# Adjacency loop of a graph block: banks cleared by one column, degrees from a column of ones, counts turned in three parts, the adapter's up weights folded into the first convolution

**Profile.** The page is one execution under the profiler, slowest core; times in us unless marked ns, Lnnn a source line. Parts: engine busy times, 40 slices in busy tenths (PEclk is TensorE's granted clock), DMA queues, the critical chain, the costliest instruction groups (busy, mean ns, idle before and its releaser), DMA issues.

```text
span 3152.2 us, 36868 instructions
## 1 busy us (share of the span) xinstructions
PE 2822.7 (90%) x13650; PEld 1740.0 (55%) x13651; DVE 1087.6 (35%) x2229; ACT 542.4 (17%) x924; POOL 383.2 (12%) x291
## 2 busy tenths in 40 slices
PE   7899999999999999998889999999998599999970
PEld 5667585555554444444455565555555477777750
DVE  6666413200036665543331238107322301000006
ACT  0111110311112333330110114003102111111111
POOL 0000000000004666671000000000000000000012
PEclk8576799999999999999899979999999799999995
DMA  2000201110100000002001220000003331122234
GB/s 70 1 1 1 51 11 25 47 35 30 30 25 1 1 1 1 1 1 69 15 25 37 78 45 25 5 0 15 15 0 128 142 155 65 35 111 114 115 116 141
DMA packets 30173, 140.69 MB, mean 45 GB/s; under 512 B 7748, under 2 KB 12351, under 8 KB 27215
## 3 DMA queue, kind: packets, MB, share of 16 engines
q1 hardware_dynamic: 18592, 88.61, 7.8%
q0 software_dynamic: 11488, 50.84, 5.6%
HBM read 115.32 MB, written 25.66 MB: 45 GB/s over the span
## 4 chain that ended last, share of the span: by engine, by line
PE 80%; DVE 10%; issue 5%; ACT 2%; DVEq 1%; POOL 1%; DMA 1%; ACTq 0%; POOLq 0%; SPq 0%
PE job_banks L536 36%; PE job_banks L982 8%; PE job_banks L993 8%; PE job_banks L793 4%; PE job_banks L827 4%; PE unit_bank L844 4%; PE job_banks L679 3%; PE unit_bank L548 1%; PE job_banks L674 1%; PE job_banks L728 1%; PE job_banks L579 1%; DVE R L1525 1%; PE unit_bank L626 1%; PE job_banks L831 1%; PE unit_bank L898 1%
## 5 line engine op out<-in xcount | busy, mean ns | idle before, releaser
L536 PE MATMUL job_banks<-F,weights 128*128 128x416 f32 (+1 forms) x2244 | 806.0, 520 | 20.6 <-DVE F L1486 5.0
L536 PEld LDWEIGHTS job_banks<-F,weights 128*128 128x128 f32 x2244 | 428.1, 192 | 386.7 <-issue 383.8
L536 PE MATMUL job_banks<-R,hstage 125*128 125x417 f32 (+1 forms) x720 | 253.4, 513 | 3.9 <-DVE hstage L1656 3.9
L1525 DVE TENSOR_REDUCE R<-job_banks 125x1 f32<-125x417 f32 x360 | 194.1, 586 | 147.0 <-PE job_banks L793 146.2
L679 PE MATMUL job_banks<-hstage 125*128 125x100 bf16 x2160 | 180.2, 263 | 27.0 <-DVE hstage L1407 25.0
L536 PEld LDWEIGHTS job_banks<-R,hstage 125*128 125x128 f32 x720 | 135.5, 189 | 119.0 <-issue 119.0
L679 PEld LDWEIGHTS job_banks<-hstage 125*128 125x128 bf16 x2160 | 154.2, 130 | 78.7 <-DVE hstage L1407 66.7
L793 PE MATMUL job_banks<-R,F 64*125 64x417 f32 x720 | 167.7, 542 | 23.5 <-DVE R L1558 11.1
L982 PE MATMUL job_banks<-kstage,R 128*128 128x128 f32 x1344 | 158.7, 281 | 8.8 <-issue 7.7
L982 PEld LDWEIGHTS job_banks<-kstage,R 128*128 128x128 f32 x1344 | 157.9, 198 | 13.7 <-issue 9.5
L827 PE MATMUL job_banks<-F,R 64*125 64x417 f32 x720 | 157.6, 514 | 1.3 <-DVE R L1525 1.3
(11 more groups left out here) (323 smaller groups left out, 3014.8 us busy)
## 6 DMA issues: line engine op xcount, KB each, us to landing
R<-in_down SPq DMA_DIRECT2D x4, 3072.0 KB, 11.1
R<-in_up SPq DMA_DIRECT2D x4, 3072.0 KB, 18.4
F<-in_down SPq DMA_DIRECT2D x4, 3072.0 KB, 11.2
F<-in_up SPq DMA_DIRECT2D x4, 3072.0 KB, 17.9
y_dram<-ystage POOLq DMA_DIRECT2D x24, 384.0 KB, 2.6
weights<-in_wqkv SPq DMA_DIRECT2D x18, 384.0 KB, 3.1
R<-in_gat_wt POOLq DMA_DIRECT2D x1, 4608.0 KB, 14.8
weights<-in_gat_w SPq DMA_DIRECT2D x12, 384.0 KB, 3.0
```

The costliest lines, as they stand in the source:

```text
L536: mm = nc.tensor.matmul(jp[s][0:m, c, 0:n], lhs(s, k), rhs(k, at, n), start=(k == 0), stop=(k == kts - 1))
L1525: V.tensor_reduce(peaks[:, t, h, c:c + 1], banks[0:TL, bank + h, 0:CW], AX.X, ALU.max).then_inc(S["turn_used"], 1)
```

**Timings so far.**

- time, median of 3: 3143.13 us
- the profiled execution's own time: 3153.85 us
- its span in the profile: 3152.2 us
- mean granted TensorE clock: 0.92 of full speed
- matmuls of the adjacency loop (line 679): 2160, that is 108 turns of 20

**Task.**

```python
def _gcn(x, W, b, row, col, ew):
    x = x @ W
    n = x.shape[0]
    deg = jax.ops.segment_sum(ew, col, num_segments=n) + 1.0
    dinv = jax.lax.rsqrt(deg)
    norm = dinv[row] * ew * dinv[col]
    agg = jax.ops.segment_sum(norm[:, None] * x[row], col, num_segments=n)
    return agg + (dinv * dinv)[:, None] * x + b
h = jax.nn.relu(x @ Wd + bd) @ Wu + bu + x        # adapter: 768 -> 24 -> 768
h = jax.nn.relu(_gcn(h, W1, b1, row, col, edge_weight))   # 768 -> 256
h = _gcn(h, W2, b2, row, col, edge_weight)                # 256 -> 768
```

**Modification.**

1. The three clearing matmuls of a set write one column each instead of 512.
2. Column 1250 of the source one-hots is 1.0 instead of 0.0, so row 125 of the last product block holds each destination's sums over all edges; `take_weights` takes 126 rows; the degree of a tile is one matmul (126 rows, one column) instead of ten. The added 1.0 of the degree is a bias of the square root.
3. The counts of a tile are turned in three parts behind three buckets; the rows of x are turned behind other buckets, and their statistics come earlier, two tiles a bucket.
4. Behind buckets 7 and 8 TensorE turns the adapter's up weights and multiplies them, with the up bias as a 25th row, by the convolution's W1: `folded` (25x256, three copies at partitions 0, 32, 64). The six up jobs, and VectorE's additions to `f0`, are gone. The convolution's product of a tile is six matmuls on `f0` and a seventh with `spread` (the adapter's 24 activations and a row of ones) against `folded`.
5. The adapter's down product is written to one bank, in three partition groups, by chunks of 500, 375 and 375 nodes.

```diff
+SPREAD = [(0, 4), (4, 3), (7, 3)]
+ROWS_AFTER = (10, 14, 15, 20, 24, 25, 30, 35, 40, 45)
+FOLD_AFTER = (7, 8)
 def counts_turned_after(n):
-    return n // 5 - 1 if n % 5 == 1 and n > 5 else None
+    return divmod(n - 6, 5) if n > 5 and n % 5 in (1, 2, 3) else None
 def row_turned_after(n):
-    return (n - 17) // 3 if n >= 17 and (n - 17) % 3 == 0 and n <= 44 else None
+    return ROWS_AFTER.index(n) if n in ROWS_AFTER else None
...
-            def turn_counts(t):
+            def turn_counts(t, group):
+                g, n = GROUPS[group]
                 pe.wait_ge(S["n_taken"], 5 * (t + 1))
-                for g, n in GROUPS:
-                    bank = side_bank()
-                    if g == GROUPS[2][0]:
-                        pe.wait_ge(S["w_taken"], 5 * (t + 1))
-                        for k in range(TT):
-                            nc.tensor.matmul(bank[0:TL, 2 * P:2 * P + 1], r10[:, k, tok(t)], ones[0:TL, 0:1], start=(k == 0),
-                                             stop=(k == TT - 1))
-                    for j in range(n):
-                        tr = nc.tensor.transpose(bank[0:TL, j * P:j * P + TL], sides[:, t % 2, g + j, :], ident[0:TL, 0:TL])
-                    tr.then_inc(S["side_done"], 1)
+                bank = side_bank()
+                if group == 2:
+                    pe.wait_ge(S["w_taken"], 5 * (t + 1))
+                    nc.tensor.matmul(bank[0:TL, 2 * P:2 * P + 1], R[0:TL + 1, (TT - 1) * N + t * TL:(TT - 1) * N + (t + 1) * TL],
+                                     ident[0:TL + 1, TL:TL + 1], start=True, stop=True)
+                for j in range(n):
+                    tr = nc.tensor.transpose(bank[0:TL, j * P:j * P + TL], sides[:, t % 2, g + j, :], ident[0:TL, 0:TL])
+                tr.then_inc(S["side_done"], 1)
+            def turn_up_weights():
+                pe.wait_ge(S["wu_in"], 64)
+                bank = side_bank()
+                for k in range(KD):
+                    tr = nc.tensor.transpose(bank[:, k * BOT:(k + 1) * BOT], wu_rows[:, k * P:(k + 1) * P], ident[0:BOT, 0:BOT])
+                tr.then_inc(S["side_done"], 1)
+            def fold_up_weights():
+                pe.wait_ge(S["gcn_w_in"], 64)
+                pe.wait_ge(S["side_used"], side[0])
+                pe.wait_ge(S["up_bias_in"], 1)
+                bank = side_bank()
+                for k in range(KD):
+                    for c in range(3):
+                        mm = nc.tensor.matmul(bank[32 * c:32 * c + BOT + 1, 0:GH], wu_feat[:, k, :], w1_part[k // 4][:, k % 4, :],
+                                              start=(k == 0), stop=(k == KD - 1))
+                mm.then_inc(S["side_done"], 1)
...
                 for c in range(3):
-                    nc.tensor.matmul(jp[b % 2][:, c, :], zrow[:, 0:P], zrow, start=True, stop=False, skip_group_check=True)
+                    nc.tensor.matmul(jp[b % 2][:, c, 0:1], zrow[:, 0:P], zrow[:, 0:1], start=True, stop=False, skip_group_check=True)
...
-            turn_counts(TT - 1)
+            for group in range(3):
+                turn_counts(TT - 1, group)
             pe.wait_ge(S["side_used"], side[0])
-            pe.wait_ge(S["n_taken"], BUCKETS)
-            pe.wait_ge(S["w_taken"], BUCKETS)
-
-            pe.wait_ge(S["small_in"], 64)
-            job(lambda s, k: wd[:, k, :], KD, on(f0), m=BOT, weights=False)
-            E.wait_all_out()
-            pe.wait_ge(S["wu_in"], 16)
-            for m in range(KD):
-                job(lambda s, k: hs[1][0:BOT, bass.ts(m, P)], 1, lambda k, at, n: hs[0][0:BOT, bass.ds(at, n)],
-                    weights=False)
-            E.wait_all_out()
+            pe.wait_ge(S["small_in"], 64)
+            for k in range(KD):
+                for c, (g, n) in enumerate(SPREAD):
+                    mm = nc.tensor.matmul(up[0][32 * c:32 * c + BOT, 0:n * TL], wd[:, k, :], f0[:, k, g * TL:(g + n) * TL],
+                                          start=(k == 0), stop=(k == KD - 1))
+            mm.then_inc(S["spread_done"], 1)
+            pe.wait_ge(S["w_taken"], BUCKETS)
...
                 for k in range(KD):
-                    mm = nc.tensor.matmul(bank[0:TL, 0:GH], f1[:, k, tok(t)], w1_part[k // 4][:, k % 4, :], start=(k == 0),
-                                          stop=(k == KD - 1))
-                mm.then_inc(S["tile_done"], 1)
+                    nc.tensor.matmul(bank[0:TL, 0:GH], f0[:, k, tok(t)], w1_part[k // 4][:, k % 4, :], start=(k == 0), stop=False)
+                if t == 0:
+                    pe.wait_ge(S["spread_out"], 3)
+                c = [g <= t < g + n for g, n in SPREAD].index(True)
+                mine = slice(32 * c, 32 * c + BOT + 1)
+                at = (t - SPREAD[c][0]) * TL
+                nc.tensor.matmul(bank[0:TL, 0:GH], spread[mine, at:at + TL], folded[mine, :], start=False, stop=True).then_inc(
+                    S["tile_done"], 1)
...
-                V.memset(hot_src[s][:, N:N + 4], 0.0)
+                V.memset(hot_src[s][:, N + 1:N + 4], 0.0)
+                V.memset(hot_src[s][:, N:N + 1], 1.0)
...
-                V.tensor_reduce(r10[:, :, b * PER:(b + 1) * PER], w_side[b % 2], AX.X, ALU.add).then_inc(S["w_taken"], 1)
+                V.tensor_reduce(r10x[:, :, b * PER:(b + 1) * PER], w_side[b % 2], AX.X, ALU.add).then_inc(S["w_taken"], 1)
...
-            for m in range(KD):
-                take(lambda s, bank, at, n: V.scalar_tensor_tensor(f1[:, m, bass.ds(at, n)], bank, col("bu", m),
-                                                                   f0[:, m, bass.ds(at, n)], ALU.add, ALU.add))
```

More of the change, by code:

```diff
@@ L75 @@
             "gat_w1": (6, 6), "gat_w2": (6, 6), "m_w1": (3, 6)}
+ROWS_AFTER = (10, 14, 15, 20, 24, 25, 30, 35, 40, 45)
+FOLD_AFTER = (7, 8)
 def counts_turned_after(n):
-    return n // 5 - 1 if n % 5 == 1 and n > 5 else None
+    return divmod(n - 6, 5) if n > 5 and n % 5 in (1, 2, 3) else None
 def row_turned_after(n):
-    return (n - 17) // 3 if n >= 17 and (n - 17) % 3 == 0 and n <= 44 else None
+    return ROWS_AFTER.index(n) if n in ROWS_AFTER else None
 def turns_after(n):
-    return sum(3 * (counts_turned_after(i) is not None) + 2 * (row_turned_after(i) is not None) for i in range(n))
+    return sum((counts_turned_after(i) is not None) + 2 * (i in ROWS_AFTER) + (i in FOLD_AFTER) for i in range(n))
 class Tally:
@@ L144 @@
 PLAN = {"rows": (TT, 0),
-        "adapter": (7, 0), "pair": (2, 0), "pairs3": (6, 0), "pairs3_back": (6, 18),
+        "pair": (2, 0), "pairs3": (6, 0), "pairs3_back": (6, 18),
         "r_in": (4, 0), "r_o1": (4, 4), "r_o2": (2, 0), "logits": (1, 0), "masks": (2, 0), "qk": (12, 0),
@@ L236, in build @@
                  "pair_hot1", "pair_used0", "pair_used1", "set_done", "w_taken", "n_taken", "side_done", "side_used",
-                 "row_normal", "diagonal_in", "deg_done", "deg_ready", "deg_root", "root_inverted", "gcn_w_in", "gcn_w2_in",
-                 "tile_done", "tile_used", "g_summed", "g_rows",
+                 "row_normal", "diagonal_in", "deg_root", "root_inverted", "gcn_w_in", "gcn_w2_in",
+                 "tile_done", "tile_used", "up_bias_in", "spread_done", "spread_out", "spread_set", "g_summed", "g_rows",
                  "c_ready", "c_saved", "c_back", "x_done", "x_saved", "x_back", "var_ready", "root_ready", "row_ready",
@@ L262, in build @@
         r10 = R[0:TL, :].rearrange("p (t n) -> p t n", t=TT)
+        r10x = R[0:TL + 1, :].rearrange("p (t n) -> p t n", t=TT)
         rk = R[:, 0:KD * N].rearrange("p (k n) -> p k n", k=KD)
@@ L305, in build @@
         ones = piece(16)
+        bd3 = piece(2)
         banks = ctx.enter_context(nc.psum_tensor("job_banks", [P, 6, 512], F32))
@@ L389, in build @@
         sets = [jp[s].rearrange("p b c -> p (b c)")[:, 0:TT * WIDE].rearrange("p (k c) -> p k c", k=TT) for s in range(2)]
-        w_side = [s[0:TL, :, PER:4 * PER].rearrange("p k (q d) -> p k d q", q=3) for s in sets]
+        w_side = [s[0:TL + 1, :, PER:4 * PER].rearrange("p k (q d) -> p k d q", q=3) for s in sets]
+        wu_rows = TC[0:BOT, TT * N // 2:TT * N // 2 + D]
+        spread = TC[0:96, TT * N // 2 + D:TT * N // 2 + D + 4 * TL]
+        wu_feat = Y[:, 3 * D:3 * D + KD * (BOT + 1)].rearrange("p (k m) -> p k m", k=KD)
+        folded = kst[0:96, 856:856 + GH]
         b1_row = kst[0:TL, GH:2 * GH]
@@ L449, in _ @@
                 sp.dma_start(dst, A[name]).then_inc(S["small_in"], 16)
+            sp.dma_start(wu_rows, A["wu"]).then_inc(S["wu_in"], 16)
+            for c in range(3):
+                sp.dma_start(bd3[32 * c:32 * c + BOT, :], A["cols"][0:BOT, COL["bd"]:COL["bd"] + 2]).then_inc(S["wu_in"], 16)
             for m in range(2):
@@ L453, in _ @@
                 sp.dma_start(w1_part[1][:, :, m * P:(m + 1) * P], w[:, 4:KD, :]).then_inc(S["gcn_w_in"], 16)
-            sp.wait_ge(S["side_done"], turns_after(45))
+            sp.wait_ge(S["side_done"], turns_after(46))
             for m in range(KD):
@@ L457, in _ @@
```

(89 more changed lines are left out.)

**Forecast.** The prediction took the loop as bound by TensorE and VectorE handing two buffers to and fro, with side work between. Loop 42, last degrees 3 and adapter and convolution 20 us sum to 65 us, so 3078 us; range 3056 to 3102.

**After the run.** New time over old: 0.9732, so faster.

The changed kernel takes 3062.99 us (3061.17 to 3065.58, 4 runs) where the kernel before, run beside it, takes 3146.11 us (3142.03 to 3155.39): a ratio of 0.9732, with a 95% interval of 0.9708 to 0.9757. That is 83 us less. The forecast was 3078 us, 65 us less.

The account below looks back on a forecast made before the run.

Parts of the forecast that it names:

- One-column clears uncover VectorE: Adjacency loop: removing the 1.44 us clearing uncovers VectorE, whose one-hots were ready some 0.4 us earlier.
- Degrees and turnings are on the path: Adjacency loop: degrees cost 2.34 us nine times; turnings, once split, fit in TensorE's waits.
- The 5 to 8 us kept for turnings that don't fit: Adjacency loop: 5 to 8 us set against the gain for turnings that don't fit after all.
- A turn's exchange stays at about 2.1 us: Adjacency loop: exchange about 2.1 us a turn, 5.5 us a bucket, 275 us for a loop of about 337.
- The fold costs 13 us: Adjacency loop: 36 passes as wide as the convolution's, 9 us at full, up to 17 at half clock, say 13.
- The adapter's down product stays at 14.6 us: Behind the loop: the down job has as many columns as before and stays at about 14.6 us.
- The six up jobs go, with their waits: Behind the loop: the six up jobs, 23.4 us with 1.6 of waits around them, go.
- the last degrees save 3 us: Behind the loop: the last tile's degrees save about 3 us.
- The seventh matmul costs 4.5 us: Convolution's product: the seventh matmul adds 20 passes to 120, near 4.5 us.
- the clock, which fewer columns might leave at its lower level: Rival, convolutions and following stage: half speed for some 70 us of work gives back 70 us, about 3150 us.

**Why the prediction was right in its direction and range, and where it was short.**

The change made the kernel 83 us faster (ratio 0.9732); 65 us were forecast, with 3056 to 3102 us as the range. The main cause is the adjacency loop, 330.4 us before and 263.5 us after in the profiles. VectorE had the next one-hots ready while TensorE was still clearing banks, taking degrees and turning counts; the change took that work off TensorE or cut it into pieces that fit in its waits, and the granted clock in the loop rose from 0.66 to 0.84 with it.

The timelines show where. Count from the first matmul of a turn to the first of the next. The 58 steps inside a bucket took 1.98 us on average and take 1.83 us now, 9 us in all. The 49 steps from one bucket to the next took 4.34 us and take 3.18 us, 57 us in all. The nine of these that held a tile's counts and degrees took 8.8 us on average; a step with a part of the counts takes 2.8 us now, with the degree or without (the two steps that also hold the fold's work left out). One of the nine, 6.9 us long, before the change:

```profile
165.66 1.30 PE L679 MATMUL job_banks<-hstage 125*128 125x100 bf16 x20 [0.53 <-DVE hstage L1407]
...
167.05 1.14 PE L629 MATMUL unit_bank<-ident,F 125*125 125x125 f32 x8
168.43 2.34 PE L626 MATMUL unit_bank<-small,R 125*125 125x1 f32 x20 [0.24 <-ACT TC L1019]
170.63 0.59 PE L629 MATMUL unit_bank<-ident,F 125*125 125x125 f32 x2
171.15 1.46 PE L674 MATMUL job_banks<-kstage 1*128 1x512 bf16 x3
172.54 1.85 PE L679 MATMUL job_banks<-hstage 125*128 125x100 bf16 x20
```

The forecast's steps, one by one:

- **One-column clears uncover VectorE and save about 0.4 us a bucket.** Right. With this one edit on the kernel before, the time fell from 3148.86 to 3132.04 us and the loop by 19.2 us, 0.38 us for each of 50 buckets, though the clears had been busy 60.7 us.
- **Degrees and turnings are on the path, and split turnings fit in TensorE's waits.** Right, though the 2.34 us read for a tile's degrees were those of a tile at the higher level of the clock; in the loop before, the nine average 3.2 us. Ten degree matmuls a tile put back into the changed kernel cost 23 us. Ten transposes in one go in place of four, four and two cost 7 to 11 us. The 5 to 8 us kept for turnings that don't fit were more than it took: a step with transposes of counts is 2.8 us long, one with those of the rows of x 3.1 us. These prices hold in the changed kernel and need not add up with the clears' to the loop's gain, as the clock differs too.
- **A turn's exchange stays at about 2.1 us, so the loop comes to 275 us before the fold and the turnings that don't fit.** This step failed. I took every turn at the length it had with TensorE at its lower level (1.85 us for 20 matmuls). By the timelines a step inside a bucket takes 2.10 us at the lower level and 1.71 us at the higher, before and after the change; 27 of the 108 turns ran at the higher level before, 71 do now. The 58 steps inside buckets average 1.83 us and not 2.1, which is 16 us of the sum; 9 us of it came with the change, and 7 us the kernel had before it.
- **The fold costs 13 us.** Missed. It takes 4.5 us, with 1.7 us ahead of it in which TensorE was waiting; ScalarE emptied the bank of the counts ahead of it only at 77.3 us, behind a table load of 1.28 us. The step from its bucket to the next took 8.9 us where others take 2.8, so the fold cost about 6 us on the path. I priced 36 passes one behind the other. In the convolution 12 passes of the same 256 columns take 2.59 us at full clock, 0.22 us each; the fold's take 0.12 us each at a mean clock of 0.62. Their outputs lie in three partition groups, and neighbouring matmuls to different groups overlap: with the loops swapped, so that each group's six matmuls follow each other, the same passes took 9.1 us, at a clock of 0.68.
- **The adapter's down product stays at 14.6 us, having as many columns.** Missed, by the same error: it takes 5.2 us, and 9.9 us with the loops swapped. That the swapped order stays below 14.6 us has a part in the clock: before, it was 0.87 over the product, against 1.00 here, which makes an estimated 12.7 us of the 14.6 at full clock. The other 2.8 us down to 9.9 may be overlap where one group's matmuls end and the next one's begin; this was not tried. The Trainium skill, "TensorE: Matmul & The Clock Gate", section "Why this matters for your kernels", gives 2.38 times for three column tiles of 32; the two orders here stand at 2.0 (9.13 to 4.47 us) and 1.9 (9.89 to 5.21 us), so the direction agrees and the figure is lower in this kernel, with 24 or 25 rows and 256 to 500 columns.
- **The six up jobs go, with their waits, and the last degrees save 3 us.** Right. From the loop's end to the down product it was 6.4 us and is 3.3 us. The stretch from the loop to the convolution shrank from 45.8 to 8.4 us, 9.4 us of which is the down product.
- **The seventh matmul costs 4.5 us.** Measured 5.5 us (29.3 to 34.8 us), which hides a larger price: at full clock a tile took 2.59 us before and takes 3.41 us now, 0.82 us more for two passes that take 0.43 us by the length of the others. Over ten tiles that is 8.2 us; the gain in clock (0.91 to 1.00) paid back the difference.
- **Against it: the clock, which fewer columns might leave at its lower level.** The opposite happened: in the loop it rose from 0.66 to 0.84, and in the two stages behind it from 0.68 and 0.91 to 1.00. The two loops with the least TensorE work (200.8 and 207.9 us busy) have the highest clocks, 0.84 and 0.85.

In the profiled stages the gain is 98.8 us, 34 us above the forecast: 25 us in the loop (16 of them the exchange, about 7 the fold) and 9 us in the down product. That the time stayed inside the range is in part luck: 6.7 us were lost in stages without an edit, and the two profiled executions lie 9 us further apart than the medians. With 98.8 us off it would have been about 3047 us, below the range.

How far the clock and the path can be parted was tested twice. Clears of 256 columns in the changed kernel left the time within the interval. Clears of 512 columns cost 17 us in two runs and 36 us in two others, and the slower two had the lower mean clock (0.930 and 0.926 against 0.940), so the clock very likely has a share in the price; that is a correlation, and among the four runs with ten degree matmuls one had 0.944 against 0.937 to 0.939 at the same time. In the profiles the clock stayed at 0.67 with the clears alone gone, and with one of the three put back it was 0.70 (clears, one of the slower runs), 0.78 (degrees) or 0.76 (bunching). So no one of the three accounts for the rise. What the moved turnings of x's rows and the fold add to it was not tried, each clock of a loop is that of one execution, and no run holds the clock fixed. So the 9 us inside the buckets are measured, but what the clock gave in the steps between buckets is not.

**What to carry to other kernels.**

Where two engines hand buffers to each other, the price of side work is what sticks out beyond the other engine's next buffer: cut it into pieces that fit in that wait, and expect a removed piece to bring only its overhang (here 45 us less busy time, with the clears alone narrowed, gave 17 us). Price a turn of such a loop at both levels of the clock, since a change to the load can move the level. Products with few output rows (24 and 25 here) are best written to different partition groups in turn, one matmul to each: the order of two loops halved them.

**What the runs showed of the hardware that was not expected.**

- The clock rose as TensorE did less. Loop by loop, busy share and granted clock: 91% and 0.66 (before), 88% and 0.70 (wide clears put back), 82% and 0.67 (before with one-column clears), 81% and 0.78 (ten degree matmuls), 82% and 0.81 (clears of 256 columns), 77% and 0.76 (counts in one go), 77% and 0.85 (partition groups one after the other), 76% and 0.84 (changed). The busy share alone does not order them. The Trainium skill, "TensorE: Matmul & The Clock Gate", section "What's actually happening", says that activity releases the throttle; taken by the busy share of these profiles, the order is rather the other way round, and what sets the clock here stays open.
- The medians of the loop's 2160 matmuls show the two levels. Before the change, then after it:

```profile
L679 PE MATMUL job_banks<-hstage x2160: 205/286/286, 22.8 to 351.6; 125*128 125x100 bf16 x197
```

```profile
L711 PE MATMUL job_banks<-hstage x2160: 205/208/286, 21.7 to 284.7; 125*128 125x100 bf16 x197
```

- A matmul with another number of rows stands between others at a price here. The seventh matmul of a convolution tile (25 rows, behind and ahead of 128 rows) adds 0.82 us where its two passes account for 0.43 us; the trace has 0.33 us without a weight load both ahead of it and behind it. That the number of rows is the reason is argued from this and was not tried.
